# Where an attention kernel places its side products, how its row maxima are turned, and how its queries lie in the stack

**Profiler page.** How to read it: one execution, slowest core, us unless ns; L and a number is a source line. 1 busy time by engine, 2 the same in 40 slices (tenths; PEclk the granted TensorE clock), 3 DMA queues, 4 the chain that set the end, 5 groups by cost and what they waited for, 6 DMA issues and landing times.

```text
span 1761.8 us, 33312 instructions
## 1 busy us (share of the span) xinstructions
PE 1698.3 (96%) x12402; PEld 693.2 (39%) x12402; DVE 1492.8 (85%) x2606; ACT 1366.5 (78%) x2480; POOL 335.7 (19%) x411
## 2 busy tenths in 40 slices
PE   3999999999999999999999999999999997699999
PEld 2333333333333333333333333333333332355555
DVE  4899999999999999999999999999999992455552
ACT  1288888888888888888888888888888887466664
POOL 4101111111111111111111111111111011322220
PEclk8599999999999999999999999999999999799999
DMA  5422323232323132324242324141313011233341
GB/s 111 64 44 52 61 41 71 46 66 43 70 40 73 40 72 38 76 37 75 36 76 37 76 36 76 33 67 35 67 35 66 10 21 38 79 104 110 107 109 72
DMA packets 61121, 106.18 MB, mean 60 GB/s; under 512 B 27296, under 2 KB 30112, under 8 KB 60960
## 3 DMA queue, kind: packets, MB, share of 16 engines
q1 hardware_dynamic: 58656, 95.66, 27.6%
q10 hardware_dynamic: 2304, 8.39, 1.2%
HBM read 34.48 MB, written 9.06 MB: 25 GB/s over the span
## 4 chain that ended last, share of the span: by engine, by line
PE 83%; DVE 11%; issue 2%; SPq 1%; DMA 1%; POOL 1%; ACT 1%; DVEq 0%; ACTq 0%; POOLq 0%
PE psum L607 26%; PE psum L578 25%; PE psum L591 10%; DVE maxes L865 9%; PE psum L673 6%; PE psum L561 4%; PE psum L645 2%; PE psum L647 2%; PE psum L646 2%; PE psum L549 2%; PE psum L514 2%; PE psum L690 1%; DVE stats L881 1%; DVE rows L849 1%; SPq L309 0%
## 5 line engine op out<-in xcount | busy, mean ns | idle before, releaser
L865 DVE TENSOR_REDUCE maxes<-psum 128x1 f32<-128x512 f32 x2048 | 1269.5, 680 | 92.3 <-PE psum L578 90.8
L779 ACT ACTIVATE probs<-psum 128x512 f32<-128x512 f32 x2048 | 1107.4, 600 | 219.2 <-PE psum L591 196.6
L578 PE MATMUL psum<-k_stack,q_stack 62*128 62x512 f32 x2048 | 785.6, 461 | 19.0 <-DVE maxes L865 8.9
L591 PE MATMUL psum<-q_stack,k_stack 64*128 64x512 f32 x2048 | 770.8, 455 | 1.2 <-ACT probs L779 1.1
L607 PE MATMUL psum<-probs,values 128*32 128x256 f32 (+1 forms) x6912 | 621.2, 431 | 0.5 <-ACT probs L779 0.5
L578 PEld LDWEIGHTS psum<-k_stack,q_stack 62*128 62x128 f32 x2048 | 329.5, 188 | 561.8 <-DVE maxes L865 445.7
L591 PEld LDWEIGHTS psum<-q_stack,k_stack 64*128 64x128 f32 x2048 | 318.7, 185 | 14.8 <-ACT probs L779 10.5
L607 PEld LDWEIGHTS psum<-probs,values 128*32 128x32 f32 x6912 | 136.2, 108 | 286.8 <-issue 228.7
L673 PE MATMUL psum<-probs,inv_den 128*128 128x512 f32 x256 | 116.5, 598 | 0.0
L411 POOL CAST parts<-neg_max 128x16 fp32r<-128x16 f32 x64 | 12.6, 196 | 538.2 <-DVE neg_max L841 538.2
L788 ACT ACTIVATE probs<-psum,params_sb 128x512 f32<-128x512 f32 x128 | 82.5, 685 | 20.6 <-PE psum L647 14.2
(11 more groups left out here) (82 smaller groups left out, 1044.6 us busy)
## 6 DMA issues: line engine op xcount, KB each, us to landing
q_stack<-q_high SPq DMA_DIRECT2D x256, 64.0 KB, 2.2
k_stack<-k_high SPq DMA_DIRECT2D x128, 128.0 KB, 4.0
x_sb<-in_x SPq DMA_DIRECT2D x16, 512.0 KB, 5.2
q_stack<-q_low SPq DMA_DIRECT2D x128, 64.0 KB, 4.0
k_stack<-k_low SPq DMA_DIRECT2D x64, 128.0 KB, 4.3
attn<-raw SPq DMA_DIRECT2D x128, 64.0 KB, 2.3
inv_den<-inv_den_rows SPq DMA_DIRECT2D x128, 64.0 KB, 2.3
values<-inv_rms_rows SPq DMA_DIRECT2D x16, 512.0 KB, 5.0
```

Of the source, the lines that this page charges most:

```text
L578: nc.tensor.matmul(psum[:, BANKS + tile % BANKS, :], q_stack[used, place, chunk // 4, p, 128 * (chunk % 4):128 * (chunk % 4) + 128], k_sta ...
L591: nc.tensor.matmul(psum[:, tile % BANKS, :], k_stack[used, place, p, 128 * chunk:128 * chunk + 128], q_stack[used, place, t, p, :], start= ...
L779: nc.scalar.activation(probs[:, tile % 8, :], psum[:, tile % BANKS, :], ACT.Exp, scale=SCALE).then_inc(probs_ready, 1)
L865: nc.vector.tensor_reduce(maxes[:, chunk // 4, j, 4 * p + chunk % 4, key_half:key_half + 1], psum[:, BANKS + max_tile(u, s, k) % BANKS, :] ...
```

**Timings so far.**

| | before |
|---|---|
| median of 3 runs | 1762.37 us (1761.8 to 1763.55) |
| profiled execution: its own time | 1763.75 us |
| its span | 1761.8 us |
| TensorE matmul busy | 1698.3 us (96%) |
| VectorE busy | 1492.8 us (85%) |
| ScalarE busy | 1366.5 us (78%) |
| GpSimd busy | 335.7 us (19%) |
| row maxima (L865), 2,048 reductions | 1269.5 us of VectorE |
| exponentials (L779), 2,048 | 1107.4 us of ScalarE |
| pieces of queries into the stack (high parts), issue to landing | 2.2 us, median |
| mean granted TensorE clock | 0.975 of full |

**Computes.**

```python
# attention layer, 8 heads of ch = 16 channels, L = 1024
hid = group_norm(x, 32 groups) * norm_w + norm_b
q, k, v = split(qkv_w @ hid + qkv_b)                 # per head
weight = softmax((q * ch**-0.25).T @ (k * ch**-0.25))  # 1024 x 1024 per head
a = v @ weight.T
x = x + proj_w @ a + proj_b
# convolution and feed-forward layer
x = x + conv_w @ gelu(rmsnorm(x) * norm1_w) + conv_b
x = x + ffn_w2 @ gelu(ffn_w1 @ (rmsnorm(x) * norm2_w) + ffn_b1) + ffn_b2
```

**Patch.** Four things change together. The side products move: they stand in steps 1, 3, 5, 7, 9 and 13 of an image's first unit and in steps 1, 5, 9 and 13 of the second, where before they stood in 3, 4, 6, 9, 13, 15 and 3, 6, 10, 13; the last K product and the second projection go to step 1 of the slot after. The maxima of a half unit are turned by one transpose of 128 x 32 in place of four of 32 x 32, and `rows` has 128 partitions; the turned rows go to the stack in 8 DMAs in place of 2. A half unit holds every second run of 128 queries, in place of 512 in a row, so that the queries of one head part go into the stack in one DMA in place of two. The DMA queue's order, GpSimd's order and the steps of the group statistics follow.

```diff
-STACK_DMAS, ROW_DMAS, HEAD_DMAS, WEIGHT_DMAS = 18, 2, 8, 6
+STACK_DMAS, ROW_DMAS, HEAD_DMAS, WEIGHT_DMAS = 12, 8, 8, 6
...
-QK_STEPS = (3, 6, 10, 13)
-SIDE_STEPS = ((3, 4, 6, 9, 13, 15), QK_STEPS)
+
+
+LAST_K, GROUP_MEAN, VALUES, GROUP_VAR, PROJ = (0, 1), (0, 3), ((0, 5), (0, 9)), (0, 7), ((0, 13), (1, 1))
+QK_STEPS = (5, 9, 13)
+SIDE_STEPS = ((1, 3, 5, 7, 9, 13), (1, 5, 9, 13))
+LAST_PROJ = (0, 15)
...
+def proj_step(b, t):
+    return LAST_PROJ if t == 1 and b == IMAGES else PROJ[t]
...
-        q_stack = sb("q_stack", [128, RING, NT, 2, HALF], fp32r)
+
+        q_stack = sb("q_stack", [128, RING, 2, 4, NT, 128], fp32r)
...
-        rows = sb("rows", [32, 128], fp32r)
+        rows = sb("rows", [128, 32], fp32r)
...
+                            at, place = ROWS * j + CH * n, (2 * c + half) % RING
                             if dst is k_stack:
-                                sp.dma_start(k_stack[at:at + CH, (2 * c + half) % RING, :, :].bitcast(fp32),
-                                             part[lines, :].bitcast(fp32)).then_inc(stack_in, 16)
-                                continue
-                            for t in range(NT):
-                                sp.dma_start(q_stack[at:at + CH, (2 * c + half) % RING, t, :, :].bitcast(fp32),
-                                             part[lines, HALF * t:HALF * t + HALF].bitcast(fp32)).then_inc(stack_in, 16)
+                                to = k_stack[at:at + CH, place, :, :]
+                            else:
+                                to = q_stack[at:at + CH, place, :, :, :, :].rearrange("r p c t i -> r p (c t i)")
+                            sp.dma_start(to.bitcast(fp32), part[lines, :].bitcast(fp32)).then_inc(stack_in, 16)
...
                 for j in range(2):
                     at = ROWS * j + MAX_ROW
-                    row = q_stack[at:at + 2, v % RING, t, :, :].bitcast(fp32).rearrange("n p f -> n (p f)")
-                    sp.dma_start(row.rearrange("n (k f) -> n k f", f=128),
-                                 rows[16 * j:16 * j + 16, :].bitcast(fp32)).then_inc(rows_in, 16)
+                    for q in range(4):
+                        of = 32 * q + 16 * j
+                        sp.dma_start(q_stack[at:at + 2, v % RING, :, :, t, 32 * q:32 * q + 32].rearrange(
+                                         "n p c i -> n (p c) i").bitcast(fp32),
+                                     rows[of:of + 16, :].bitcast(fp32)).then_inc(rows_in, 16)
...
-                if half == 0 and has_image(b + 1):
-
+                if has_image(b + 1):
                     at_least(sp, scores_ready, u * TILES)
-                    stack(b + 1, 1)
-                if has_unit(u + 1):
-                    maximum_rows(u + 1, 0)
-                if half == 1 and has_image(b + 2):
-
-                    at_least(sp, scores_ready, u * TILES)
-                    stack(b + 2, 0)
+                    stack(b + 1, half)
                 if half == 1 and EARLY_X <= b + 5 < IMAGES:
                     at_least(sp, x_rest_in, 16 * (b + 5 - EARLY_X))
                     load_x(b + 5, x_rest_in)
+                if has_unit(u + 1):
+                    maximum_rows(u + 1, 0)
...
+            def add_projection(b, t):
+                pool.wait_ge(proj_taken, b * NT + (t + 1))
+                half_image = image_of_x(b, HALF * t, HALF)
+                nc.gpsimd.tensor_tensor(out=half_image, in0=attn[:, HALF * t:HALF * t + HALF],
+                                        in1=half_image, op=ALU.add).then_inc(added, 1)
+
             def slot(b, parity, half, part=None):
                 u = b * 2 + half
+                if half == 0 and has_image(b + 1):
+                    split(k_full, k_high, k_low, b + 1, 1)
+                if half == 1 and has_image(b - 1) and part in (None, 0):
+                    add_projection(b - 1, 1)
                 if has_unit(u) and part in (None, 1):
                     maximum_parts(u, 1)
-                if half == 0:
-                    if has_image(b + 2):
-                        group_statistics(b)
-                        scale_and_shift(b)
-                    if has_unit(u + 1):
-                        maximum_parts(u + 1, 0)
-                    if has_image(b - 1) and part in (None, 2):
-
-                        pool.wait_ge(inv_in, b * (16 * HEADS))
-                        pool.wait_ge(heads_in, b * (2 * 16 * HEAD_DMAS))
-                        nc.gpsimd.tensor_tensor(out=attn[:, :], in0=attn[:, :], in1=inv_den[:, :],
-                                                op=ALU.mult).then_inc(attn_ready, 1)
-                    if has_image(b - 1) and part in (None, 3):
-                        for t in range(NT):
-
-                            pool.wait_ge(proj_taken, (b - 1) * NT + (t + 1))
-                            half_image = image_of_x(b - 1, HALF * t, HALF)
-                            nc.gpsimd.tensor_tensor(out=half_image, in0=attn[:, HALF * t:HALF * t + HALF],
-                                                    in1=half_image, op=ALU.add).then_inc(added, 1)
-                if half == 1:
-                    if has_image(b + 2):
-                        split(q_full, q_high, q_low, b + 2, 0)
-                    if has_unit(u + 1):
-                        maximum_parts(u + 1, 0)
-                    if has_image(b + 2):
-                        split(k_full, k_high, k_low, b + 2, 1)
+                if half == 0 and has_image(b + 2):
+                    group_statistics(b)
+                    scale_and_shift(b)
+                if has_unit(u + 1):
+                    maximum_parts(u + 1, 0)
+                if half == 1 and has_image(b + 2):
+                    split(q_full, q_high, q_low, b + 2, 0)
+                if half == 0 and has_image(b - 1) and part in (None, 2):
+                    pool.wait_ge(inv_in, b * (16 * HEADS))
+                    pool.wait_ge(heads_in, b * (2 * 16 * HEAD_DMAS))
+                    nc.gpsimd.tensor_tensor(out=attn[:, :], in0=attn[:, :], in1=inv_den[:, :],
+                                            op=ALU.mult).then_inc(attn_ready, 1)
+                if half == 0 and has_image(b - 1) and part in (None, 3):
+                    add_projection(b - 1, 0)
+                    if b == IMAGES:
+                        add_projection(b - 1, 1)
...
+            def qk_product(c, n):
+                weight, t = ((wq, 0), (wq, 1), (wk, 0), (wk, 1))[n]
+                if n > 0 and c > 0:
+                    pe.wait_ge(qk_full, c * 4 + n)
+                nc.tensor.matmul(qk_bank(c, n), weight[:, :], hid[:, HALF * t:HALF * t + HALF],
+                                 start=True, stop=True).then_inc(qk_ready, 1)
...
+                if (half, s) == LAST_K and has_image(b + 1):
+                    qk_product(b + 1, 3)
+                if (half, s) == GROUP_MEAN and (has_image(c) or has_image(b + 1)):
+                    at_least(pe, qk_full, images_until(b + 1) * 4)
+                if (half, s) == GROUP_MEAN and has_image(c):
+                    pe.wait_ge(gn_stats, b + 3)
+                    nc.tensor.matmul(misc[:, 0:1], group_mean[:, :], mean_var[:, 0:1],
+                                     start=True, stop=True).then_inc(gn_mean, 1)
+                if (half, s) == VALUES[0] and has_image(b + 1):
+                    if has_image(c):
+                        pe.wait_ge(mean_taken, b + 3)
+                    values_of(b + 1, 0)
+                if (half, s) == GROUP_VAR and has_image(c):
+                    at_least(pe, mean_taken, b + 3)
+                    at_least(pe, v_full, b * 2 + 3)
+                    pe.wait_ge(gn_mix, b + 3)
+                    nc.tensor.matmul(misc[:, 0:1], group_mean[:, :], g_mix, start=True, stop=True).then_inc(gn_group, 1)
+                if (half, s) == VALUES[1] and has_image(b + 1):
+                    if has_image(c):
+                        pe.wait_ge(gn_var, b + 3)
+                    pe.wait_ge(v_full, b * 2 + 3)
+                    values_of(b + 1, 1)
...
-                elif s in QK_STEPS and has_image(c):
+                if half == 1 and s in QK_STEPS and has_image(c):
                     n = QK_STEPS.index(s)
                     if n == 0:
                         pe.wait_ge(hid_ready, b + 3)
                         at_least(pe, gn_var, b + 3)
                         at_least(pe, v_full, images_until(b + 1) * 2)
                         at_least(pe, proj_taken, images_until(b - 1) * NT)
-                    elif not fills(b):
-                        pe.wait_ge(qk_full, b * 4 + (8 + n))
-                    weight, t = ((wq, 0), (wq, 1), (wk, 0), (wk, 1))[n]
-                    nc.tensor.matmul(qk_bank(b, n), weight[:, :], hid[:, HALF * t:HALF * t + HALF],
-                                     start=True, stop=True).then_inc(qk_ready, 1)
+                    qk_product(c, n)
...
-                                 q_stack[used, place, chunk // 4, p, 128 * (chunk % 4):128 * (chunk % 4) + 128],
```

(82 more changed lines are left out.)

**Outcome.** The kernel now needs 1.0% less time.

| | before | after |
|---|---|---|
| median | 1762.32 us (4 runs) | 1744.12 us (1743.13 to 1744.5, 4 runs) |
| ratio | | 0.9895 (95% interval 0.9878 to 0.9912) |
| span of the profiled execution | 1761.8 us | 1742.2 us |
| VectorE busy | 1492.8 us | 1455.7 us |
| row maxima on VectorE: busy, idle before | 1269.5, 92.3 us | 1275.6, 113.8 us |

What follows compares the result with a forecast made beforehand. The prediction took row maxima on VectorE to bound attention. From 1762 us it took 40 for shorter turns and 15 for the new places, and added 5 for late turns and ScalarE: 1712 us, between 1690 and 1745.

Steps and rivals of the forecast that it cites:

- What set the pace: In attention, row maxima on VectorE set the pace: 0.62 us each, 79.4 us of an image's 88.54 us.
- Forty microseconds from the turns: One 128 x 32 transpose costs what a 32 x 32 does; each of 64 turns saves 0.62 us of VectorE.
- Fifteen microseconds from the places: Side products share steps with copies: ten disturbed places an image, not thirteen; 1.0 us an image, 15 us in all.
- Late rows as the way to be slower: Every turn's rows land 1.5 us too late; 64 stalls cost 96 us, giving 1803 us; chance of slower 0.09.
- The estimate of 5.4 us for eight issues: After a turn, eight row DMAs need 5.4 us to issue, since two took 1.35 us; rows arrive about 7.6 us after it.
- The 5 us that the sum allowed: Allowance of 5 us added for late turns and for ScalarE, which has a copy and an eviction in one step.

**Why the prediction was right and wrong.**

**What set the pace: wrong, and this is the step that failed.** The prediction said that the row maxima on VectorE set the pace of attention, since sixteen of them in a row took 0.62 us each, four to a step of 2.48 us; so it priced 37 to 40 us of VectorE's work at its full length. TensorE sets the pace. With each maximum taken over half of its columns VectorE lost 489 us of busy time, and the changed kernel went from 1744.12 to 1727.47 us only; 8 of these 17 us came before the first scores, and a plain step (one with neither a product nor an accumulator copy) kept its 2.48 us, with VectorE idle 0.48 us in each half and ScalarE idle 0.15 us, both until TensorE's next tile. The 0.62 us were TensorE's rhythm seen from VectorE: two score tiles for the maxima came every 1.24 us, and the timeline joins reductions between which the gaps are small. Where VectorE had to catch up, in a run whose side products compute 128 of their 512 columns and whose turns take four transposes, 19 reductions took 11.52 us, 0.606 us each; so near were the two engines.

The 1744.1 us lie inside the forecast range of 1690 to 1745 us by 0.9 us only, and that is no credit to the sum behind it: 50 us were forecast and 18 came.

The Trainium skill, in "Perfetto Trace Analysis", section "Identifying the Most-Contended Engine", has the engine with the highest occupancy optimized first, and TensorE judged by its utilization in FLOPs and by the busy share of its weight loads. By the loads the choice here is VectorE, 85% against 39%; TensorE's utilization in FLOPs was not worked out. The measurement decides otherwise: a third less work on VectorE gave 1% of the time.

**Forty microseconds from the turns: the size of the job was right, its worth was not.** One transpose of 128 x 32 took 0.20 us as estimated, and VectorE was busy 37 us less. But with the four transposes and the two row DMAs put back into the changed kernel it took 1752.8 us, so the whole shortening was worth about 8 us there (0.4% between the ratios to the kernel before, 0.9939 and 0.9895). A VectorE job costs here only what it makes TensorE wait: three idle transposes added to each half unit just before a product made VectorE busy 18 us longer and cost 1 us, which is within the scatter, and a step earlier 15 us longer and cost 6. In the kernel before, the wait after a turn was plainly seen in one step only, step 5 of the second unit, 3.05 us in place of 2.48, where group statistics (0.69 us) and a turn (0.83 us) stand close together; with the new turn alone it took 2.48 us.

**Fifteen microseconds from the places: near in size, wrong in mechanism.** The prediction counted gaps in VectorE and expected fewer; they grew from 4.2 to 5.8 us an image. The number of product steps stayed at eight, each 3.4 us before and after. What went is the extra time of the steps that copy the accumulator: without a product steps 1 and 9 took 2.64 to 2.80 us, 0.16 to 0.32 us more than a plain step, and a step with product and copy takes 3.39 us, as if the copy weren't there. Not all of that extra was the copy's: with every maximum taken over half of its columns it is 0.08 to 0.12 us, and the rest was a wait for VectorE. With the maxima halved so in both kernels, VectorE hardly delays either, and an image still takes 87.57 us with the old places and 87.05 us with the new ones, all of it in the copy steps, and the kernels 1738.5 and 1727.5 us. So about 11 of the 18 us are from the places (with the new stack and queue order that go with them; 2.7 of the 11 fall before the first exponential, for a reason that no run isolates), and the remaining 7 from less waiting for VectorE. That 15 us had been forecast for the places is near to 11 by luck.

**Late rows as the way to be slower: right as a mechanism, and avoided.** The estimate of 5.4 us for eight issues measured 5.28 us. With the new turn alone in the old places the rows came late, a step that waited for them took 3.79 us in place of 2.48, and the kernel took 1776.0 us against 1763.5 us. In the changed kernel the queue is free at the turns in the middle of the run, and no wait of TensorE is put down to the rows; the stack there takes 12 DMAs a unit in place of 18, and the rows of the next unit's first half come last in the order. The 5 us that the sum allowed for late rows and for ScalarE's copy and eviction in one step are not seen: a step with both takes 3.39 us, as one without the copy.

**The cause, in one sentence:** attention runs at TensorE's pace, 2.48 us a plain step and 3.4 us one with a product, and the change could only take away what TensorE lost beside its own work, 0.96 us an image (88.51 to 87.55 us, 15.4 of the 18.2 us; the first exponential comes another 1.6 us earlier), of which 0.52 us (87.57 to 87.05 us) are still gained when VectorE has slack, by the places, and the other 0.44 us are waits for VectorE. A second pair of runs divides it much the same way: with the new places and the old turn an image takes 87.95 us, 0.56 us less than before, and the new turn takes off the other 0.40 us.

Of the waits for VectorE 0.50 us an image are left in the changed kernel (87.55 against 87.05 us with halved maxima), 0.42 us of it in step 7 of the first unit, which takes 3.07 us in place of 2.65: there the reciprocals stand.

What stays open: what makes TensorE take 0.57 us for half a step's value products, and why the weight loads stand idle for 0.41 us before the score tiles of a plain half step, whether VectorE is loaded or not. Nor is it shown how the copy costs its step 0.08 to 0.12 us: no engine waits for the copy there, and the order of the tiles differs too, three pairs before the first value products and one after, where a plain step has two and two. The Trainium skill, "TensorEngine Tiling (Array Packing)", section "Key Properties", says that a change of tiling mode drains TensorE, and this kernel goes from tiles of 64 rows to tiles of 32 columns and back in each half step; the idle loads agree with that, but no run here takes the change of mode away. The interleaving of the queries, the queue's order and GpSimd's order were not tried by themselves either.

**What to carry to other kernels.**

Two engines that take nearly the same time in a step could not be told apart here by busy shares or by gaps: halve the work of one and see whether the step gets shorter. Before an engine's job is priced at its length, look for the instruction of the pacing engine that waits for it, and price that wait. Try a side job in a step that loses time anyway: here a product took 3.39 us in a step with the accumulator copy, no more than in one without.

**What was not expected of the hardware.**

- A transpose costs the same for 32 and for 128 partitions (198 and 200 ns), but three of 32 x 32 that all read and wrote the same 32 partitions took 0.34 us together, where the turn's four, which read four different groups of partitions, took 0.83 us. Only these two cases were seen.
- A plain step away from turns and VectorE's other small jobs has the same length, 2.45 to 2.48 us, with VectorE's busy time in the run anywhere between 967 and 1494 us.
- A row DMA keeps the queue busy for about 0.61 us with 16 rows of 128 bytes and for 0.65 us with 16 rows of 512; splitting a transfer in four cost nearly four times the issue (5.28 us for eight, 1.35 us for two).
